# Block-diagonal attention operands filled by DMA, and one 512-column matmul for the keys-on-partitions scores

**Profiler page.** The page is one execution under the profiler, slowest core; times in us unless marked ns, Lnnn a source line. Parts: engine busy times, 40 slices in busy tenths (PEclk is TensorE's granted clock), DMA queues, the critical chain, the costliest instruction groups (busy, mean ns, idle before and its releaser), DMA issues.

```text
span 588.1 us, 11324 instructions
## 1 busy us (share of the span) xinstructions
PE 476.0 (81%) x3850; PEld 383.1 (65%) x3850; DVE 417.2 (71%) x1082; ACT 330.3 (56%) x805; POOL 141.5 (24%) x135
## 2 busy tenths in 40 slices
PE   1689989899598694887986986998947878968696
PEld 1467767677476573566765765776846768868486
DVE  7486756666955888887778778784588777872444
ACT  1576857768452223644844844854858657749620
POOL 5100100101520134032132122100533433423800
PEclk9799999999697987695996996998869998999889
DMA  7400000000000000000000000000000000000000
GB/s 199 158 2 20 1 19 3 0 18 0 1 1 2 1 19 1 0 20 1 2 19 2 2 0 0 0 2 2 1 0 1 1 1 18 0 18 2 0 1 36
DMA packets 6087, 8.37 MB, mean 14 GB/s; under 512 B 2080, under 2 KB 3744, under 8 KB 5920
## 3 DMA queue, kind: packets, MB, share of 16 engines
q1 hardware_dynamic: 6048, 7.87, 4.2%
HBM read 6.82 MB, written 1.05 MB: 13 GB/s over the span
## 4 chain that ended last, share of the span: by engine, by line
PE 39%; DVE 24%; issue 18%; ACT 10%; POOL 7%; POOLq 1%; DVEq 0%; ACTq 0%
PE bank L675 5%; PE bank L686 4%; PE bank L647 4%; DVE negm L1245 3%; POOL V L592 3%; PE bank L843 3%; PE bank L662 3%; PE bank L672 2%; PE bank L695 2%; PE bank L787 2%; DVE QK L1139 2%; ACT OS L1034 2%; DVE MT L1254 1%; PE bank L789 1%; PE bank L788 1%
## 5 line engine op out<-in xcount | busy, mean ns | idle before, releaser
L946 ACT ACTIVATE P<-bank 128x512 f32<-128x512 f32 x128 | 76.6, 598 | 57.7 <-PE bank L675 54.7
L1245 DVE TENSOR_REDUCE negm<-bank 128x4 bf16<-128x512 f32 x128 | 87.3, 686 | 27.0 <-PE bank L662 25.8
L675 PE MATMUL bank<-QT,KD 128*128 128x128 f32 x512 | 84.8, 289 | 0.0
L662 PE MATMUL bank<-KD,QT 128*128 128x512 f32 x128 | 67.7, 534 | 18.8 <-DVE QT L1155 10.8
L675 PEld LDWEIGHTS bank<-QT,KD 128*128 128x128 f32 x512 | 70.0, 198 | 0.0
L787 PE MATMUL bank<-wqkv_hi,QK 128*128 128x384 f32 x128 | 51.4, 402 | 7.5 <-DVE QK L1411 6.8
L686 PE MATMUL bank<-P,V 128*32 128x128 f32 x1024 | 56.3, 293 | 0.4
L672 PE MATMUL bank<-MT,sel 128*128 128x128 bf16 x512 | 52.2, 226 | 0.0
L647 PE MATMUL bank<-ident,QK 128*128 128x128 f32 x256 | 42.4, 321 | 10.3 <-issue 5.0
L788 PE MATMUL bank<-wqkv_lo,QK 128*128 128x384 f32 x128 | 46.2, 361 | 0.0
L789 PE MATMUL bank<-wqkv_hi,QK 128*128 128x384 f32 x128 | 45.9, 359 | 0.0
(11 more groups left out here) (196 smaller groups left out, 1039.8 us busy)
## 6 DMA issues: line engine op xcount, KB each, us to landing
CT<-ctx_dram SPq DMA_DIRECT2D x8, 256.0 KB, 3.1
wide<-wqkv_dram SPq DMA_DIRECT2D x1, 1536.0 KB, 6.4
X<-x_dram SPq DMA_DIRECT2D x4, 256.0 KB, 5.2
out_dram<-X SPq DMA_DIRECT2D x4, 256.0 KB, 2.0
wmo<-wmo_dram SPq DMA_DIRECT2D x1, 512.0 KB, 6.9
wkv<-wkv_dram SPq DMA_DIRECT2D x2, 128.0 KB, 3.3
w_int<-wg_dram SPq DMA_DIRECT2D x1, 192.0 KB, 5.4
w_int<-wu_dram SPq DMA_DIRECT2D x1, 192.0 KB, 5.5
```

The costliest lines, as they stand in the source:

```text
L662: nc.tensor.matmul(bank[S_BANK[n % 2]][:], QT[:, s, t, :], KD[:, s, t].rearrange("p j k -> p (j k)"), start=True, stop=True).then_inc(L.s_ ...
L675: i = nc.tensor.matmul(dst[:, j * S:(j + 1) * S], KD[:, s, t, j, :], QT[:, s, t, :], start=False, stop=True, skip_group_check=True)
L946: nc.scalar.activation(P[:, n % PRING, :], bank[ST_BANK[n % 2]][:], ACT.Exp, scale=SCORE_SCALE)\
L1245: V_.tensor_reduce(negm[:, s, 4 * t:4 * t + 4], bank[S_BANK[n % 2]][:].rearrange("p (j k) -> p j k", j=4), AX, ALU.max, negate=True).then_ ...
```

**Old kernel.**

| | before |
|---|---|
| time, median of 3 runs | 591.5 us (588.86 to 596.27) |
| span of the profiled execution | 588.1 us |
| TensorE matmul busy | 476.0 us (81%) |
| weight load busy | 383.1 us (65%) |
| VectorE busy | 417.2 us (71%) |
| ScalarE busy | 330.3 us (56%) |
| GpSimd busy | 141.5 us (24%) |
| TensorE busy, 100 to 140 us (layer 0) | 36.88 of 40 us, granted clock 1.00 |
| TensorE busy, 300 to 340 us (layer 1) | 33.72 of 40 us, granted clock 0.87 |
| VectorE busy, the same two stretches | 26.31 and 32.91 us |
| one issue of a DMA on SyncE (`bo`, at 9.51 us) | 0.43 us |

**Task.**

```python
q = (query @ Wq.T).reshape(B, T, H, D).transpose(0, 2, 1, 3)
k = (key @ Wk.T).reshape(B, T, H, D).transpose(0, 2, 1, 3)
v = (value @ Wv.T).reshape(B, T, H, D).transpose(0, 2, 1, 3)
...
att = jnp.einsum('bhqd,bhkd->bhqk', q, k) * scale
att = jax.nn.softmax(att, axis=-1)
y = jnp.einsum('bhqk,bhkd->bhqd', att, v)
y = y.transpose(0, 2, 1, 3).reshape(B, T, C)
return y @ Wo.T
```

**Change tried.** The key copy becomes a single copy of the whole bank into a new plain tile `KT`. Four DMAs on SyncE's queue spread it into `KD`, one for each 32 partitions, and four more spread `QT` into a new block-diagonal `QD`; both now hold two samples instead of four. The keys-on-partitions scores of a unit become one matmul: `KT` as weights against the 512 columns of `QD`. The queue issues the spread of the next sample's keys before that of this sample's queries, and it waits until the scores two samples back have read the buffer. The context loads move into the same sequence. To make room, `OS`, `ON` and `OT` hold two samples.

```diff
-        QK4 = sb("QK4", [128, GROUP, 2, H, 4, D])
+        QKa, QKb = (sb(n, [128, 2, 2, H, 4, D]) for n in ("QKa", "QKb"))
         QT = sb("QT", [128, GROUP, TILES, S], F32R)
-        KD = sb("KD", [128, GROUP, TILES, 4, S], F32R)
+        KT = sb("KT", [128, GROUP, TILES, S], F32R)
+        QD, KD = (sb(n, [128, 2, TILES, 4, S], F32R) for n in ("QD", "KD"))
...
-        OS = sb("OS", [128, GROUP, 4 * S])
+        OS = sb("OS", [128, 2, 4 * S])
...
-            with sp.Fori(1, GROUPS) as g:
-                sp.wait_ge(L0.proj_ps, GROUP * g)
-                load_ctx(L0, g)
-            sp.wait_ge(L0.proj_ps, B)
-            load_ctx(L1, 0)
-            with sp.Fori(1, GROUPS) as g:
-                sp.wait_ge(L1.proj_ps, GROUP * g)
-                load_ctx(L1, g)
+
+            def spread_heads(dst, src, n, landed):
+
+                for j in range(4):
+                    r = slice(32 * j, 32 * j + 32)
+                    sp.dma_start(dst[r, n % 2, :, j, :].bitcast(F32), src[r, n % GROUP].bitcast(F32)).then_inc(landed[n % 2], 16)
+
+            def spread_k(L, n):
+                if n % GROUP == 0:
+                    following = n // GROUP + 1
+                    if following < GROUPS:
+                        sp.wait_ge(L.proj_ps, GROUP * following)
+                        load_ctx(L, following)
+                    elif L is L0:
+                        sp.wait_ge(L0.proj_ps, B)
+                        load_ctx(L1, 0)
+                sp.wait_ge(L.k_sb, n + 1)
+                if n >= 2:
+                    sp.wait_ge(L.s_ps, TILES * (n - 1))
+                elif L is L1:
+                    sp.wait_ge(L0.s_ps, TILES * B)
+                spread_heads(KD, KT, n, L.kd_in)
+
+            def spread_q(L, n):
+                sp.wait_ge(L.q_sb, n + 1)
+                if n >= 2:
+                    sp.wait_ge(L.st_ps, TILES * (n - 1))
+                elif L is L1:
+                    sp.wait_ge(L0.st_ps, TILES * B)
+                spread_heads(QD, QT, n, L.qd_in)
+
+            sp.wait_ge(zeros, 2)
+            for L in (L0, L1):
+                spread_k(L, 0)
+                for n in range(B):
+                    if n + 1 < B:
+                        spread_k(L, n + 1)
+                    spread_q(L, n)
...
-                 "turn": (7, 10, 14, 17), "move1": (7, 11, 14, 17), "move2": (8, 12, 15, 18)},
+                 "turn": (7, 10, 14, 17), "move1": (7, 11, 14, 17)},
...
                         if t == 0:
                             pe.wait_ge(L.q_sb, GROUP * g + s + 1)
-                            k_moved(GROUP * g + s + 1)
+                            pe.wait_ge(L.kd_in[s % 2], 64 * (GROUP // 2 * g + s // 2 + 1))
                         wait(pe, L.max_done, UNITS * g + n - len(S_BANK) + 1)
-                        nc.tensor.matmul(bank[S_BANK[n % 2]][:], QT[:, s, t, :], KD[:, s, t].rearrange("p j k -> p (j k)"),
+                        nc.tensor.matmul(bank[S_BANK[n % 2]][:], QT[:, s, t, :], KD[:, s % 2, t].rearrange("p j k -> p (j k)"),
                                          start=True, stop=True).then_inc(L.s_ps, 1)
...
                         if t == 0:
                             pe.wait_ge(L.mt_sb, GROUP * g + s + 1)
+                            pe.wait_ge(L.qd_in[s % 2], 64 * (GROUP // 2 * g + s // 2 + 1))
                         for j in range(4):
                             nc.tensor.matmul(dst[:, j * S:(j + 1) * S], sel[:, 4 * t + j, :], MT[:, s, :],
                                              start=(j == 0), stop=False, skip_group_check=True)
-                        for j in range(4):
-                            i = nc.tensor.matmul(dst[:, j * S:(j + 1) * S], KD[:, s, t, j, :], QT[:, s, t, :],
-                                                 start=False, stop=True, skip_group_check=True)
-                        i.then_inc(L.st_ps, 1)
+                        nc.tensor.matmul(dst[:], KT[:, s, t, :], QD[:, s % 2, t].rearrange("p j q -> p (j q)"),
+                                         start=False, stop=True, skip_group_check=True).then_inc(L.st_ps, 1)
...
                     def move1(s):
-                        if layer == 0 and isinstance(g, int) and g + s == 0:
-                            act.wait_ge(zeros, 2)
                         act.wait_ge(L.k_ps, GROUP * g + s + 1)
                         wait(act, L.st_ps, UNITS * (g - 1) + TILES * (s + 1))
-                        nc.scalar.copy(*k_block(s, 0))
-                        nc.scalar.copy(*k_block(s, 1))
-
-                    def move2(s):
-                        nc.scalar.copy(*k_block(s, 2))
-                        nc.scalar.copy(*k_block(s, 3)).then_inc(L.k_sb, 1)
+                        nc.scalar.copy(KT[:, s].rearrange("p t k -> p (t k)"), bank[SIDE[1]][:]).then_inc(L.k_sb, 1)
```

More of the change, by code:

```diff
@@ L121, in build @@
         P = sb("P", [128, PRING, 4 * S])
-        OS = sb("OS", [128, GROUP, 4 * S])
+        OS = sb("OS", [128, 2, 4 * S])
         osum = sb("osum", [128, GROUP, H])
-        ON = sb("ON", [128, GROUP, C])
-        OT = sb("OT", [128, GROUP, S])
+        ON = sb("ON", [128, 2, C])
+        OT = sb("OT", [128, 2, S])
         wide = sb("wide", [128, 3, GROUP * 2 * C])
@@ L154, in build @@
         ATT = sb("ATT", [128, T])
-        XT_hi, XT_lo = (QK4[:, i, 0].rearrange("p h a d -> p (h a d)").bitcast(F32R) for i in range(2))
+        XT_hi, XT_lo = (QKa[:, i, 0].rearrange("p h a d -> p (h a d)").bitcast(F32R) for i in range(2))
         rwT = QT[:].rearrange("p s t q -> p s (t q)")
         WSUM = GROUP * 3 * ED
-        weighted = [u[:].rearrange("p a b -> p (a b)")[:, 0:2 * WSUM].rearrange("p (two s c) -> p two s c", two=2, s=GROUP)
-                    for u in (P, OS, HT)]
+        weighted = [u[:, 0:2 * WSUM].rearrange("p (two s c) -> p two s c", two=2, s=GROUP)
+                    for u in (P[:].rearrange("p a b -> p (a b)"), QKb[:].rearrange("p s w h a d -> p (s w h a d)"),
+                              HT[:].rearrange("p a b -> p (a b)"))]
         sums = V[:].rearrange("p s h w -> p (s h w)")[:, 0:2 * WSUM].rearrange("p (two s c) -> p two s c", two=2, s=GROUP)
@@ L229, in __init__ @@
                 self.v_moved = sem(f"{layer}_v_moved")
+                self.kd_in = [sem(f"{layer}_kd{n}_in") for n in range(2)]
+                self.qd_in = [sem(f"{layer}_qd{n}_in") for n in range(2)]
         class HeadNormSems(AttentionSems):
@@ L343, in parts @@
         def parts(s, w, lo):
-            v = QK4[:, s, w].rearrange("p h (a b) d -> p h a b d", a=2)
+            v = (QKa, QKb)[s // 2][:, s % 2, w].rearrange("p h (a b) d -> p h a b d", a=2)
             return (v[:, :, lo, :, :] if w == 0 else v[:, :, :, lo, :]).bitcast(F32R)
-        def k_block(s, j):
-            r = slice(32 * j, 32 * j + 32)
-            return KD[r, s, :, j, :], bank[SIDE[1]][r, :].rearrange("p (t k) -> p t k", t=TILES)
         def twice(src):
@@ L395, in build @@
         WHEN = ({"stats": 0, "var": 0, "xh": 1, "xt": 3, "project": (3, 4, 5, 6), "lo": (3, 4, 5, 7),
-                 "turn": (7, 10, 14, 17), "move1": (7, 11, 14, 17), "move2": (8, 12, 15, 18)},
+                 "turn": (7, 10, 14, 17), "move1": (7, 11, 14, 17)},
                 {"stats": 0, "var": 0, "xh": 1, "xt": 2, "project": (3, 4, 4, 5), "sum": (3, 4, 4, 5), "newton": 6,
                  "scale_k": 6, "scale_q": 6, "rope1": 6, "rope2": 6, "hi": (6, 9, 10, 12), "lo": (6, 9, 11, 13), "rest1": 7,
-                 "rest2": 7, "turn": (8, 10, 13, 16), "move1": (8, 11, 14, 17), "move2": (8, 11, 14, 18)})
+                 "rest2": 7, "turn": (8, 10, 13, 16), "move1": (8, 11, 14, 17)})
         def side_steps(layer, g, prepare):
@@ L552, in _ @@
             token_rstd(L0, 0)
-            nc.gpsimd.memset(KD[:, 2:4].rearrange("p s t j k -> p (s t j k)").bitcast(F32), 0.0).then_inc(zeros, 1)
+            nc.gpsimd.memset(QD[:].rearrange("p s t j k -> p (s t j k)").bitcast(F32), 0.0).then_inc(zeros, 1)
             attention(L0, 0)
@@ L647, in turn @@
                                 i = nc.tensor.transpose(bank[SIDE[w]][:, t * S:(t + 1) * S],
-                                                        QK4[:, s, w, 4 * t:4 * t + 4].rearrange("p h a d -> p (h a d)"), ident[:])
+                                                        (QKa, QKb)[s // 2][:, s % 2, w, 4 * t:4 * t + 4].rearrange("p h a d -> p (h a d)"), ident[:])
                             i.then_inc(ready, 1)
@@ L694, in step_o @@
                     for t in range(TILES):
-                        i = nc.tensor.transpose(bank[M_BANK][:, t * S:(t + 1) * S], OS[:, s, t * S:(t + 1) * S], ident[:])
+                        i = nc.tensor.transpose(bank[M_BANK][:, t * S:(t + 1) * S], OS[:, s % 2, t * S:(t + 1) * S], ident[:])
                     i.then_inc(L.otok_ps, 1)
@@ L699, in step_on @@
                     pe.wait_ge(L.on_ready, GROUP * g + s + 1)
-                    nc.tensor.transpose(bank[M_BANK][:, M_ONT], ON[:, s, :], ident[:]).then_inc(L.ont_ps, 1)
```

(23 more changed lines are left out.)

**Forecast.** TensorE was taken to set most of the pace in the two attention layers. Matmul saving -23, spread waits +21 and clock +7 us summed to +5, so 597 us, with a range of 582 to 620 us.

**Outcome.** Run time went up by 3.8%.

The changed kernel takes 613.37 us (median of 4 runs, 609.07 to 617.59) against 590.6 us for the kernel before beside it: a ratio of 1.0384, 95% interval 1.0335 to 1.0433. It is 23 us slower. Where a kernel's executions include one that is over 1.5% slower than its fastest, medians and ranges count it here and the ratios do not. The profiled execution has a span of 614.1 us against 588.1 us.

The account below looks back on a forecast made before the run.

Parts of the forecast that it names:

- 21 us lost to the wait for the spreads: Both attention layers: 13 us in layer 0, 4 us in layer 1, 4 us at the layer starts.
- slower: Whole kernel: the changed kernel takes clearly longer than the one before; chance 0.36.
- no clear change: Whole kernel: the time stays within the band of no clear difference from before; chance 0.47.
- The delay of the keys: Between turning the keys and the first score: last spread lands at 136.6 instead of matmul start 135.20, put at 1.6 us later.
- The 2 us charged to the start of each layer: Start of both attention layers: added delay of 2 us each, 4 us in all.
- The saving: Keys-on-partitions scores: one matmul for four, 0.45 to 0.24 us per unit; 13 us in layer 0, 10 in layer 1.
- its 13 us of saving: Layer 0's share of the 23 us that the single matmul was to save.
- The clock: Attention layers: stops bring low-clock spells of about 3.5 us per group, 14 us in all; 7 us added at even odds.
- the prediction's 14 us: Total cost if every group had a low-clock spell of about 3.5 us, before halving at even odds.
- The base of the stop: Before the first score in layer 0: TensorE already stops about 2 us, growing to above 3 us.
- Layer 1: Second attention layer: matmul saves 10 us as VectorE partly holds TensorE; waits cost 4 us, its start 2 us.

**Why the direction was right and the size wrong.**

The prediction was 597 us, 5 us more than the kernel before: 23 us saved by the matmul, 21 us lost to the wait for the spreads, 7 us to the clock. It gave "slower" a chance of 0.36 and "no clear change" 0.47, and its range reached 620 us. Measured were 613.37 us, 23 us more.

**What caused the outcome.** TensorE waits for the keys' spread (the four DMAs that fill the block-diagonal key tile) before a sample's first score. With every spread still moving, but with nobody waiting for one (the scores read constants in place of the spread tiles), the kernel took 575.23 us instead of 613.37; with the keys' wait alone taken away it took 583.31 us. The wait has a path of its own: one key copy (0.59 us), three DMA issues of about 0.6 us ahead of the fourth, and 2.03 us from the start of the fourth until it has landed. For the first sample that a group turns, this is 4.6 us from the end of the transposes to the landing (97.95 to 102.53), where four copies on ScalarE had needed 3.0 us to the last write (124.02 to 127.04). In layer 0 it stopped TensorE before two samples of each group, for 2.04 to 2.36 us in the later three groups (4.84 and 2.66 us in the first), and the two stops looked at closely, of 2.06 and 2.34 us, were each followed by a spell at the low clock worth about 1.5 us. Together these are 7.4 us in their group (41.5 us against 34.1 us with nobody waiting), and layer 0 took 174.9 instead of 143.5 us.

**The delay of the keys, predicted at 1.6 us, was right, by luck in its parts.** The prediction put 4.0 us between copy and score, from three issues of 0.43 us ahead of the last and a landing of 2.7 us; measured were 4.1 and 4.2 us, from issues of 0.6 us and a landing of 2.0 us, both counted from the start of the last issue. Two errors cancelled. From the first sample's transposes to its first score the kernel before took 4.31 us (122.96 to 127.27) and the changed one 5.79 us (96.87 to 102.66), 1.5 us more. Two samples of each group of layer 0 stop, as predicted. The 2 us charged to the start of each layer were 2.3 us in layer 0 (5.91 us from transposes to first score against 3.65) and 0.8 in layer 1 (6.62 against 5.80). The Trainium skill, page "DMA: Bandwidth & Descriptors", section "Anatomy of one DMA — SWDGE (gpsimd) path", puts a fixed cost of about 2 us on a transfer however small; it is given for another path of issue. The 2.0 and 2.1 us here for 64 KB, from SyncE's queue, agree.

**The saving, predicted at 23 us, was the step that failed.** It had two faults. The price was off: the one 512-column matmul with keys on partitions takes 0.28 to 0.30 us in the chain of waits, not the 0.24 us of the 512-column matmul with queries on partitions, so a unit (the scores of four heads) saves about 0.16 us and not 0.21. And it was counted where it could not be kept. The kernel in which nobody waits shows what the matmul and the lighter ScalarE are worth together: 17 us of 592 by the medians, 2.65 us per group of layer 0. Of these, 1.9 us lie between the first and the third transposes of a group (12.3 us, 83.31 to 95.60, against 14.2, 86.23 to 100.44), that is, in just the stretch that the spread now sets; 0.7 of the 1.9 are the stops of 0.27 and 0.42 us that the four key copies had caused. A faster TensorE only comes sooner to a wait whose end is set by a DMA. Outside that stretch, from the third transposes to the first of the next group, the changed kernel gained 0.6 us per group (21.94 against 22.52 us). The prediction subtracted the full saving of layer 0 and added the delay beside it; its 13 us of saving were 2.3, or 3.6 if the one unit between each stop and the next transposes is counted in. The second sample's delay comes out at 1.4 us (8.17 us from its transposes to its score against 5.97, less 0.8 us by which its transposes ran slower). With two delays of 1.5 and 1.4 us and 3.0 us of low clock per group, less the 3.6, an estimate for the layer is 20 us, of the 22.1 by which it was longer than before.

**The clock, predicted at 7 us by even odds, was real and larger.** In layer 0 the granted clock fell from 1.00 to 0.91 (60 to 140 us). From the first keys-on-partitions work behind a stop to the next transposes, matmuls ran at the lower level (granted clock 0.50 from 104.40 to 106.80 us). Compared between stretches of the same work, the low clock costs 1.5 us behind a stop; by an estimate that takes two such stops in all four groups, 12 us over the layer. In layer 1 the clock hardly moved (0.87 and 0.88 from 300 to 340 us), so the loss is counted for layer 0 alone; the prediction's 14 us was near, its odds were not. The Trainium skill, page "TensorE: Matmul & The Clock Gate", section "HAM oscillation — how this bites in real kernels", describes this for a kernel with thin matmuls: a wait for a DMA in each round lets the clock fall, and each round starts slow. The trace agrees, though the waits on that page are of about 3 to 5 us and those here of 2.0 to 2.4; with the stops gone the clock was 0.98, with the same traffic.

**The base of the stop was misread.** The prediction said that TensorE stopped about 2 us at this point before. It had read the gap in the chain of waits, which ran through ScalarE; TensorE's timeline of the kernel before shows 0.42 us of idle there (and 0.26 at the other sample):

```profile
135.20 0.50 PE L662 MATMUL bank<-KD,QT 128*128 128x512 f32 x1 [0.42 <-ACT KD L934]
```

So the stops did not grow from 2 to above 3 us, but from 0.3 and 0.4 to 2.1 and 2.3 us. The clock fell all the same.

**Layer 1** was predicted at -10 us for the matmul and +4 for the wait, with +2 at its start. It took 3.0 us more (175.9 against 172.9), and with nobody waiting 3.1 us less (169.8): the saving was a third of what was counted, and the waits cost 6.1 us, as much as was charged. The trace gives a reason for the small saving: before the first score of each later group TensorE waited 2.2 to 2.3 us for VectorE's copy of the queries before the change, and 2.7 to 3.0 us with nobody waiting for a spread.

**What was ruled out.** Traffic: with it unchanged, or higher per second, the kernel was 38 us faster without the waits. The queries' spread in the changed kernel: 0.7 us of stops. It is next in line: with only the keys' wait gone, TensorE stopped 9.7 us for it. That the delay is issue and landing, not work: with two of the four key issues moved to ScalarE's queue the stops of the later two groups of layer 0 fell to 1.1 to 1.5 us and the time to 594.65 us; with the second sample's transposes one unit and its copies two units earlier, and nothing else, it fell to 592.72 us. With the keys copied by ScalarE as before and only the queries spread by DMA it took 592.93 us, no better than before; its trace has no stop for a spread, and the plain copy is then a fifth copy in front of exponentials that TensorE waits for, which is argued from the chain and not tested alone. What stays open: the low clock was never separated from the stops, so its 1.5 us rests on the comparison of two stretches in two kernels, and the 2.6 us by which the part behind the attention layers was longer in the changed kernel (188.1 against 185.5 us, no changed step in it) have no cause shown. Over the five other kernels that part took 185.1 to 188.3 us, and 187.7 in the fastest of them, so it does not follow the wait.

**What to carry to other kernels.**

When copies on an engine become DMAs, write down the whole path from the producer's end to the consumer's start (every issue of the queue in turn, then the landing) and compare it with the work that the schedule places between them; the engine time saved is no part of that comparison. A saving upstream of a wait that something else sets is worth nothing, so count it only in the stretches where its engine sets the pace. If the path is too long, moving the producer one or two steps ahead in the fixed order can win back what the wait took: here two numbers gave back 20 us, to the time of the kernel before.

**What the hardware showed that was not expected.**

- One issue of a 64 KB spread (32 partitions, 2 KB contiguous each at the source, four pieces of 512 bytes at the target) held SyncE's queue for 0.58 to 0.60 us, 2.52 us for four, while a 64 KB load over 128 partitions took 0.43 us to issue. The four issues in a row take longer than one piece from its issue to its landing (2.0 us).
- Idle times of TensorE of 2.06 and 2.34 us were followed by matmuls at the low clock level (transposes of 1.80 us instead of 1.04), while behind idle times of 1.03 to 1.35 us the same transposes took 1.04 us.
- 128 DMAs for keys and 128 for queries, at 57 to 71 GB/s beside the running attention, did not slow the other engines' work: the mean exponential on ScalarE took 599 ns (598 before) and the mean maximum on VectorE 687 ns (686).
